# Patch embedding in two row halves and four groups of images, with the first attention work made ahead of the last group

## What was changed

The pixels of a pair of images now lie in partitions 0 to 47 or in partitions 64 to 111, and the transposed weights lie in both halves. The matmuls of two pairs alternate between the two halves of rows and write two PSUM banks. Even pairs come on SyncE's queue, odd pairs on ScalarE's, where the text comes behind the first odd pair and the attention's weights ahead of the last; the weights of later layers (slow_W, out_W and two biases) go to SyncE's queue. The weight transposes of the embedding are 32 matmuls in place of 16 transposes. Four images make a group with norm, transposes and copies of its own. The attention's weight products and the first image's queries stand ahead of the last group's embedding; the last group's transposes stand behind the first attention step. The splitting of the expert weights in high and low parts moves into the attention's steps 1 to 3, and out_W's transposes behind the attention. The scratch of the attention no longer shares memory with that of the embedding. The diff is cut to its core:

```diff
-        tokW_raw = embed("tokW_raw", [D, CHANNELS * PATCH * PATCH])
-        tokWT = embed("tokWT", [CHANNELS * PATCH, PATCH, D])
-        pixels = embed("pixels", [CHANNELS * PATCH, IMAGES * GRID * SIDE])
+        tokW_raw = embed("tokW_raw", [D, D * PATCH])
+        PIX = CHANNELS * PATCH
+        tokWT = embed("tokWT", [D + PIX, PATCH, D])
+        pixels = embed("pixels", [D + PIX, IMAGES // 2 * GRID * SIDE])
         cen0 = embed("cen0", [P, TILES, D])
         sq0 = embed("sq0", [P, TILES, D])
...
-            return x_both[:, :, P * g:P * g + P], ps[:, g, 0:3 * P].rearrange("p (u r) -> p r u", r=3)
+            return x_both[:, :, P * g:P * g + P], ps[:, 6 + g % 2, 0:3 * P].rearrange("p (u r) -> p r u", r=3)
+        PATCH_BANKS = (2, 4, 2, 4)
+        FOURS = IMAGES // 4
...
+        def load_pair(eng, q):
+            pix_v = pixels[:, :].rearrange("p (n i w) -> p n i w", n=IMAGES // 2, i=GRID)
+            for n in (2 * q, 2 * q + 1):
+                slot = q // 2 * 2 + n % 2
+                for k in range(CHANNELS):
+                    p0 = D * (q % 2) + PATCH * k
+                    eng.dma_start(pix_v[p0:p0 + PATCH, slot, :, :], x[n, k, :, :].rearrange("(i y) w -> y i w", y=PATCH))\
+                       .then_inc(ld_image[q], 16)
...
-            sp.dma_start(tokW_raw[:, :], tok_W).then_inc(ld_tok, 16)
-            pix_v = pixels[:, :].rearrange("p (n i w) -> p n i w", n=IMAGES, i=GRID)
-            for n in range(IMAGES):
-                for k in range(CHANNELS):
-                    sp.dma_start(pix_v[PATCH * k:PATCH * k + PATCH, n, :, :], x[n, k, :, :].rearrange("(i y) w -> y i w", y=PATCH))\
-                      .then_inc(ld_image[n // 2], 16)
+            sp.dma_start(tokW_raw[:, 0:PIX * PATCH], tok_W).then_inc(ld_tok, 16)
+            for qq in range(FOURS):
+                load_pair(sp, 2 * qq)
...
+            load_pair(act, 1)
+            hv = h[:, :, :].rearrange("p (q r) d -> p q r d", r=3)
+            tv = txt.rearrange("(q two) s d -> two s q d", two=2)
+            act.dma_start(hv[D:P, :, 0, :], tv[0, 0:D, :, :]).then_inc(ld_text, 16)
+            act.dma_start(hv[0:D, :, 1, :], tv[0, D:P, :, :]).then_inc(ld_text, 16)
+            act.dma_start(hv[:, :, 2, :], tv[1, :, :, :]).then_inc(ld_text, 16)
+            load_pair(act, 3)
+            load_pair(act, 5)
             act.dma_start(Wq_raw[:, :, :], Wq.rearrange("(h k) c -> k h c", k=D)).then_inc(ld_attn, 16)
             for half in range(2):
...
-            act.wait_ge(ld_moe, 9 * 16)
-            act.activation(W1s[:, :, :], W1_raw[:, :, :], ACT.Copy).then_inc(split_high, 1)
-            act.wait_ge(wr_set, 1)
-            act.activation(fsplit[:, :], fraw[:, :], ACT.Copy).then_inc(split_high, 1)
+            load_pair(act, 7)
...
+            def patch_deviations(qq):
+                act.wait_ge(patch_var, qq + 1)
+                t = slice(6 * qq, 6 * qq + 6)
+                act.activation(stat[:, 1, t], stat[:, 1, t], ACT.Sqrt).then_inc(patch_std, 1)
+            def take_even(g):
+                act.wait_ge(x_turned, g + 1)
+                to, source = taken(g)
+                act.activation(to, source, ACT.Copy).then_inc(x_taken_a, 1)
+            for qq in range(FOURS - 1):
+                patch_deviations(qq)
+                if qq:
+                    take_even(2 * qq - 2)
             act.wait_ge(wt_ready, 1)
-            act.activation(Nh[:, :, :], ps[0:D, 4, :].rearrange("p (m n) -> p m n", n=P), ACT.Copy, scale=SCALE).then_inc(split_high, 1)
-            act.wait_ge(var_ready, 1)
-            act.activation(stat[:, 1, :], stat[:, 1, :], ACT.Sqrt).then_inc(std_ready, 1)
+            act.activation(Nh[:, :, :], ps[0:D, 1, :].rearrange("p (m n) -> p m n", n=P), ACT.Copy, scale=SCALE).then_inc(split_high, 1)
             act.wait_ge(wt_ready, 2)
-            act.activation(WvT[:, :], ps[:, 7, 256:384], ACT.Copy).then_inc(split_high, 1)
-            act.activation(WoT[:, 0:8, :], ps[:, 6, :], ACT.Copy).then_inc(wt_evac, 1)
-            act.activation(WoT[:, 8:12, :], ps[:, 7, 0:256], ACT.Copy).then_inc(wt_evac, 1)
-            act.activation(WoutT[:, :, :], ps[:, 7, 384:512], ACT.Copy).then_inc(wt_evac, 1)
+            act.activation(WvT[:, :], ps[:, 3, 256:384], ACT.Copy).then_inc(split_high, 1)
+            act.activation(WoT[:, 0:8, :], ps[:, 2, :], ACT.Copy).then_inc(wt_evac, 1)
+            act.activation(WoT[:, 8:12, :], ps[:, 3, 0:256], ACT.Copy).then_inc(wt_evac, 1)
+            patch_deviations(FOURS - 1)
+            take_even(4)
...
+                if isinstance(s, int) and s == 0:
+                    take_even(6)
+                if isinstance(s, int) and s == 2:
+                    act.wait_ge(ld_moe, 9 * 16)
+                    act.activation(W1s[:, :, :], W1_raw[:, :, :], ACT.Copy).then_inc(split_high, 1)
+                    act.wait_ge(wr_set, 1)
+                    act.activation(fsplit[:, :], fraw[:, :], ACT.Copy).then_inc(split_high, 1)
...
-                last = tr(ps[0:CHANNELS * PATCH, px // 8, D * (px % 8):D * (px % 8) + D], tokW_raw[:, px:CHANNELS * 256:PATCH])
+                c0, row = D * (px % 8), tokW_raw[:, px:D * PATCH:PATCH]
+                for g in range(2):
+                    last = mm(ps[D * g:D * g + D, px // 8, c0:c0 + D], row, ident[0:D, 0:D])
             last.then_inc(tokw_ready, 1)
-            pe.wait_ge(tokw_evac, 2)
-            for q in range(8):
-                pe.wait_ge(ld_image[q], 2 * CHANNELS * 16)
+            def embed_images(qq):
+                wait(pe, patch_used, qq - 2)
+                for g in range(2):
+                    pe.wait_ge(ld_image[2 * qq + g], 2 * CHANNELS * 16)
                 for px in range(PATCH):
-                    c0 = 2 * GRID * SIDE * q + px
-                    last = mm(ps[:, 2 + q // 4, D * (q % 4):D * (q % 4) + D], pixels[:, c0:c0 + 127 * PATCH + 1:PATCH],
-                              tokWT[:, px, :], start=(px == 0), stop=(px == PATCH - 1))
-                if q % 4 == 3:
-                    last.then_inc(embed_ready, 1)
-            pe.wait_ge(ld_attn, 5 * 16)
-            for m in range(PAIRS):
-                for g in range(2):
-                    hd, c0 = 4 * (m // 2) + 2 * g + m % 2, P * m + D * g
-                    last = mm(ps[0:D, 4, c0:c0 + D], Wq_raw[:, hd, :], Wk_raw[:, :])
-            last.then_inc(wt_ready, 1)
-            for k in range(12):
-                for half in range(2):
-                    c0 = columns(block_at(k), half)
-                    mm(ps[D * half:D * half + D, 6 + k // 8, D * (k % 8):D * (k % 8) + D], Wo_raw[:, c0:c0 + 505:8], ident[0:D, 0:D])
-            mm(ps[:, 7, 256:384], Wv_raw[:, :, :], ident[0:D, 0:D].unsqueeze(1).to_broadcast([D, 2, D]))
-            pe.wait_ge(ld_slow, 7 * 16)
-            for c in range(2):
-                last = tr(ps[:, 7, 384 + D * c:448 + D * c], outW_raw[:, P * c:P * c + P])
-            last.then_inc(wt_ready, 1)
-            pe.wait_ge(split_high, 3)
+                    c0 = 2 * GRID * SIDE * qq + px
+                    for g in range(2):
+                        rows_ = slice(D * g, D * g + PIX)
+                        last = mm(ps[:, PATCH_BANKS[qq] + g, 0:D], pixels[rows_, c0:c0 + 127 * PATCH + 1:PATCH],
+                                  tokWT[rows_, px, :], start=(px == 0), stop=(px == PATCH - 1))
+                last.then_inc(embed_ready, 1)
+            def turn_images(qq):
+                pe.wait_ge(patch_norm, qq + 1)
+                wait(pe, x_taken_a, qq)
+                wait(pe, x_taken_v, qq)
+                for g in range(2 * qq, 2 * qq + 2):
+                    for i in range(3):
+                        last = tr(ps[:, 6 + g % 2, P * i:P * i + P], xn[:, 3 * g + i])
+                    last.then_inc(x_turned, 1)
+            def attention_weights():
+                pe.wait_ge(ld_attn, 5 * 16)
+                pe.wait_ge(tokw_evac, 2)
+                for m in range(PAIRS):
+                    for g in range(2):
+                        hd, c0 = 4 * (m // 2) + 2 * g + m % 2, P * m + D * g
+                        last = mm(ps[0:D, 1, c0:c0 + D], Wq_raw[:, hd, :], Wk_raw[:, :])
+                last.then_inc(wt_ready, 1)
+                pe.wait_ge(patch_used, 3)
+                for k in range(12):
+                    for half in range(2):
+                        c0 = columns(block_at(k), half)
+                        mm(ps[D * half:D * half + D, 2 + k // 8, D * (k % 8):D * (k % 8) + D], Wo_raw[:, c0:c0 + 505:8], ident[0:D, 0:D])
+                mm(ps[:, 3, 256:384], Wv_raw[:, :, :], ident[0:D, 0:D].unsqueeze(1).to_broadcast([D, 2, D])).then_inc(wt_ready, 1)
...
-            pe.wait_ge(wt_evac, 3)
-            pe.wait_ge(split_high, 4)
-            pe.wait_ge(norm_ready, 1)
-            for g in range(8):
...
-                    last = tr(ps[:, g, P * i:P * i + P], xn[:, 3 * g + i])
-                last.then_inc(x_turned, 1)
-            pe.wait_ge(x_taken_a, 4)
-            pe.wait_ge(x_taken_v, 4)
```

(153 more changed lines are left out.)

## The computation

```python
def _L0_tok_ref(x, W, b):
    patches = _patchify(x, PATCH)                      # (16, 64, 768)
    return jnp.einsum('bnk,ek->bne', patches, W) + b   # 64 features
...
def _L0_attn_ref(x, Wq, Wk, Wv, Wo):                   # 8 heads, one shared k and v
    q = jnp.einsum('bsc,oc->bso', x, Wq).reshape(b, s, H, KD).transpose(0, 2, 1, 3)
    k = jnp.einsum('bsc,oc->bos', x, Wk)
    v_conv = jnp.einsum('bsc,oc->bos', x, Wv)
    v = v_conv.reshape(b, s, KD)
    attn = jax.nn.softmax(jnp.einsum('bhsd,bdt->bhst', q, k) * scale, axis=-1)
    ctx = jnp.einsum('bhst,btd->bhsd', attn, v)
    ctx = ctx.transpose(0, 2, 1, 3).reshape(b, H * KD, s)
    out = jnp.einsum('bcp,oc->bop', ctx, Wo)
...
h = _L0_tok_ref(x, L0_tok_W, L0_tok_b)
h = jnp.concatenate([h, txt], axis=1)                  # (16, 192, 64)
h = h + _L0_attn_ref(_layernorm(h, axis=-1), L0_attn_Wq, ...)
h = h + _L0_ffn_ref(...)      # 8 experts, two kept
h = h + _L1_attn_ref(...)     # recurrent fast-weight attention
h = h + _L1_ffn_ref(...)      # half of the rows kept by rank
```

## Where the time went without the edit

| | |
|---|---|
| time, median of 3 (lowest to highest) | 1061.85 us (1061.52 to 1066.08) |
| the profiled execution: time, span | 1060.27 us, 1058.5 us |
| mean granted TensorE clock | 0.862 |
| PE, DVE, ACT, POOL busy in the span | 80%, 76%, 27%, 46% |
| embedding matmuls | 56.0 us busy, 256 records |
| HBM read | 5.71 MB |

### One profiled run, no edit

The page is one execution under the profiler, slowest core; times in us unless marked ns, Lnnn a source line. Parts: engine busy times, 40 slices in busy tenths (PEclk is TensorE's granted clock), DMA queues, the critical chain, the costliest instruction groups (busy, mean ns, idle before and its releaser), DMA issues. The chain is left out here.

```text
span 1058.5 us, 10621 instructions
## 1 busy us (share of the span) xinstructions
PE 846.7 (80%) x3626; PEld 531.4 (50%) x3626; DVE 806.6 (76%) x1059; ACT 283.7 (27%) x860; POOL 482.6 (46%) x200
## 2 busy tenths in 40 slices
PE   5988999965999067888888898987979797679473
PEld 5987777744444033444444554444535354345362
DVE  0235777756444828778999999999999999997687
ACT  0015766652444034332222112111110110000231
POOL 2000000010000027689999988977969696841101
PEclk9998999996999666788888988988889788999775
DMA  9600000000000000000000000000000000000001
GB/s 130 86 1 2 1 2 1 1 1 1 1 0 0 0 1 0 1 1 1 0 1 0 1 1 0 1 0 1 0 1 0 1 0 1 0 1 0 1 0 30
DMA packets 17618, 7.08 MB, mean 7 GB/s; under 512 B 10012, under 2 KB 17382, under 8 KB 17574
## 3 DMA queue, kind: packets, MB, share of 16 engines
q1 hardware_dynamic: 12960, 5.12, 3.6%
q10 hardware_dynamic: 4390, 1.24, 1.0%
q0 software_dynamic: 224, 0.14, 0.2%
HBM read 5.71 MB, written 0.79 MB: 6 GB/s over the span
## 5 line engine op out<-in xcount | busy, mean ns | idle before, releaser
L699 PE MATMUL ps<-prod,ident 128*128 128x384 f32 x816 | 312.0, 542 | 35.0 <-DVE prod L1321 35.0
L699 PEld LDWEIGHTS ps<-prod,ident 128*128 128x128 f32 x816 | 169.8, 213 | 185.9 <-issue 52.4
L417 POOL TENSOR_TENSOR prod<-keys 128x2304 f32<-128x2304 f32 (+2 forms) x45 | 203.4, 4534 | 57.2 <-DVE ps L1300 56.0
L1321 DVE TENSOR_TENSOR prod<-values,ps 128x1536 f32<-128x1536 f32 (+1 forms) x110 | 177.8, 1627 | 4.5 <-PE ps L699 3.9
L699 PE MATMUL ps<-slowT,xT 64*128 64x486 f32 (+3 forms) x224 | 95.9, 742 | 41.8 <-ACT beta L635 41.0
L425 POOL TENSOR_TENSOR prod<-keys,QE 128x1536 f32<-128x1536 f32 (+3 forms) x40 | 118.4, 2961 | 10.2 <-DVE ps L1334 10.1
L387 POOL MEMSET expert_mask<- 128x3072 f32 x1 | 2.7, 2657 | 226.3 <-DVE h L1184 226.3
L1300 DVE TENSOR_REDUCE ps<-prod 128x72 f32<-128x2304 f32 (+2 forms) x45 | 102.9, 2289 | 3.2 <-POOL prod L417 3.1
L408 POOL TENSOR_TENSOR keys<-exp_qk,relu_qk 128x384 f32<-128x384 f32 x16 | 15.9, 996 | 166.5 <-ACT beta L635 166.5
L549 ACT ACTIVATE probs<-ps,negmax 128x192 f32<-128x192 f32 x192 | 78.0, 419 | 45.0 <-DVE negmax L1155 44.4
L699 PE MATMUL ps<-xn,ident 128*128 128x384 f32 x208 | 73.2, 496 | 2.4 <-POOL xn L444 1.6
(11 more groups left out here) (202 smaller groups left out, 1330.4 us busy)
## 6 DMA issues: line engine op xcount, KB each, us to landing
pixels<-in_x_dram SPq DMA_DIRECT2D x48, 64.0 KB, 7.5
out_dram<-h SPq DMA_DIRECT2D x3, 256.0 KB, 2.6
W_raw<-in_L_ffn_W_dram SPq DMA_DIRECT2D x2, 256.0 KB, 3.9
h<-in_txt_dram ACTq DMA_DIRECT2D x2, 128.0 KB, 9.6
h<-in_txt_dram ACTq DMA_DIRECT2D x1, 256.0 KB, 19.2
W_sb<-in_L_ffn_W_dram SPq DMA_DIRECT2D x1, 256.0 KB, 4.4
tokW_raw<-in_L_tok_W_dram SPq DMA_DIRECT2D x1, 192.0 KB, 3.7
Wq_raw<-in_L_attn_Wq_dram ACTq DMA_DIRECT2D x1, 128.0 KB, 4.7
```

Of the source, the lines that this page charges most:

```text
L417: pool.tensor_tensor(GRAM_ROWS[m % 2][:, 0:n, :], KK[:, 3 * c:3 * c + n, :], by_unit(KK[:, t, :], n), ALU.mult).then_inc(gram_prod, 1)
L699: return pe.matmul(o, lhsT, rhs, start=start, stop=stop)
L1321: dve.tensor_tensor(by_width(SUM_ROWS[m % 3][:, 0:n, :]), by_width(UU[:, first:first + n, :]), over_width(weights[:, first:first + n, :]), ...
```

## Forecast, written ahead of the run

TensorE bounded the kernel up to the first row maximum, then transfers would; that maximum 33 us earlier, less about 4 us given back, made 29 us off: 1033 us, 8 times in 10 between 1021 and 1046 us.

## On the chip

Run time went down by 2.3%.

The changed kernel takes 1037.93 us (median of 4 runs, 1035.5 to 1041.53) against 1061.68 us of the kernel before (median of 4, 1060.97 to 1066.08). The ratio is 0.9772, with a 95% interval of 0.975 to 0.9795: 23.75 us less. The profiled execution took 1036.79 us, with a span of 1035.1 us against 1058.5.

What follows compares the result with a forecast made beforehand.

Steps and rivals of the forecast that it cites:

- The bound, TensorE up to the first row maximum, and the overlap: Start up to 89.25 us: TensorE bounds; overlapping row halves at 0.115 us a record take 256 embedding records from 56 to 29 us.
- Transfers become the limit: Embedding: roughly 4.2 MB at 115 GB/s need 37 us, so the last group of four images ends near 45 us.
- ScalarE held back by issuing its transfers, 4 us: Before its first square root ScalarE issues 32 transfers, blocking when the queue is full; norms piling up behind cost 4 us.
- The last group's bias and norm ahead of the first maximum, about 5 us: End of the start phase: the last group's bias and norm stand before the first row maximum, about 5 us.
- The first row maximum, the start of the first softmax, 33 us earlier: Start of the attention's softmax: the first row maximum comes near 56 us in place of 89.25, 33 us earlier.
- Given back, about 4 us: First attention steps: a quarter's transposes and copies, weight splitting and an extra table load cost about 4 us.
- The extra table load: First attention steps: one more table load, counted within the about 4 us given back, without a size of its own.
- No overlap leaves 12 us of gain: Embedding: if the row halves did not overlap, about 12 us of gain would remain, time 1050 us; no chance of its own.
- The clock over the whole attention, the way to be slower: Attention's 140 us at granted clock 0.77 throughout: about 40 us cost, near 1073 us; chance of slower overall 0.03.

## Looking back

### Why the prediction was right, and where its steps were not

The main cause of the measured outcome is that neighbouring matmuls of the embedding alternate between the two halves of TensorE's rows and overlap there. Matmuls that alternate between the halves take 0.113 us a record in place of 0.218; run one half after the other, with everything else of the change in place, they took 0.200 us and the kernel 1059.5 us. Put alone into the kernel before, the halves brought it from 1062.2 to 1041.7 us. So the halves are worth 20.5 to 21.6 us of the 23.75, and queues, groups and order together 2 to 4. The alternation also changes the PSUM bank from one matmul to the next, and no run parted the bank from the rows.

**The bound, TensorE up to the first row maximum, and the overlap: right.** The pace was foretold as 0.115 us a record from the attention's scores, and measured 0.113. That the halves overlap was a sound inference; that the two figures agree so closely is luck. The scores move 192 columns and were read where the kernel before had a granted clock of 1.00:

```profile
92.00:94.00 2.00, 1.02 (x10) 0.66 (x8) 2.00 (x5) 1.44 (x7) 0.00 (x0) 1.00 0.02 4
```

The embedding moves 64 columns, and by the paces in the last section most likely ran at the lower level, at which the same scores take 1.67 / 8 = 0.209 us (at 62.70 us in the changed kernel).

The Trainium skill, "TensorE: Matmul & The Clock Gate", section "The mechanism" (Part 3), states that a weight load overlaps a running matmul only when it is for another group of rows. By that rule a load for the same rows has to wait; the embedding agrees, with 0.218 us a record before the change and 0.200 with the alternation alone undone, against 0.113. Two other rows go beyond the rule. The transposes of Wo, the attention's output weights, all use the same 64 rows and one PSUM bank for 32 records at a time, and only alternate between the two halves of the output partitions; they take 3.12 / 47 = 0.066 us a record, and the weight products beside them, of the same shape but with one output half, 1.86 / 15 = 0.124. So matmuls that alternate between the output halves overlap too, on the same rows and without a change of bank. And the gate matmuls, which load 128 columns for 8 moving ones, take 0.21 us a record at the lower level, about as long as the embedding with its 64 moving ones did without alternation. If the embedding ran at that level, nearly all of a record's time is its load, and the loads of the two halves would have to run beside each other to reach 0.113; this is worked out from paces and was not tried by itself. The Trainium skill, "TensorEngine Tiling (Array Packing)", section "Theoretical Speedup", gives up to 2 for dimensions of at most 64; this case measured 0.218 / 0.113 = 1.93.

**Transfers become the limit: wrong.** The prediction divided 4.2 MB by 115 GB/s and let the last group of four images wait for its pixels until 37 us, so that it ended near 45. The 115 GB/s are a mean over 50 us that include idle ones; the changed kernel moved 5.67 MB in its first 36 us, 158 GB/s. TensorE lost only 4.04 us to pixels, in front of the second group; with all pixels on one queue the first maximum came no more than 2.9 us later. After that TensorE was bound by its own work, in series: embedding, the weight products, the first queries, the last embedding. The last group ended at 54 us, since the prediction left the work that stands ahead of it, 9.1 us (37.94 to 47.02), out of its chain. With the last group's embedding and norm put back ahead of the attention's first work it ended at 44.85 us (start 37.64, 7.21 long). So the prediction's 45 us fit TensorE's own work without those 9.1 us, by luck, and not a wait for transfers.

**ScalarE held back by issuing its transfers, 4 us: right in kind, wrong in worth.** Its first table load starts at 21.85 us, behind its transfers, and VectorE waited 3.06 us for that root. But TensorE had 4.04 us of waiting for pixels at the same time and went on to the second group; no such delay stands ahead of the first maximum. The prediction's reason, a full queue, is not shown: one issue of the kernel before took 5.78 us, and no run tells why. In the changed kernel ScalarE's 24 pixel transfers took 0.5 to 0.7 us each to issue, on average of a run of them.

**The last group's bias and norm ahead of the first maximum, about 5 us: right.** They took 5.8 us, from 54.08 to 59.85. With the last group put back in its plain place they left that spot, and the first maximum came 3.0 us earlier; but hardly any of that reached the end (1036.97 against 1037.93 us). Of the 3.0 us 2.0 went in one step of the attention, from the second to the third image, which ran at the lower granted clock (0.50 from 68 to 72 us) in that kernel.

**The first row maximum, the start of the first softmax, 33 us earlier: 29.4 us.** The terms that the prediction names, 45, 4 and 5 us, add up to 54 us and not to its 56; the other 2 us have no term. Against the measured 59.85 us, 9.1 us of work were missing, the 4 us of ScalarE and the 2 without a term were too many, and the norm was 0.8 longer. So the largest miss was in good part hidden by the others.

**Given back, about 4 us: 6.0 us.** The last group's transposes between first and second image cost 2.6 us, the split weights between fourth and fifth 1.9, of which the sixth regained 0.7; with rounding that makes 3.9 us in the attention, what the prediction had for all of it. The extra table load that it counted there did not come: ScalarE's last load, at 58.21 us, ended ahead of the first maximum, and no other follows in the attention. Another 2.7 us, for which the prediction had no term, went between the sixth image and the expert mask: 1.1 in the 24 transposes ahead of the expert layer's gates, which ran at a granted clock of 0.50, and 1.6 from there on, mostly in the gate matmuls, whose second half fell to the lower level (0.58) where before they had run at the higher; about 0.6 us came back later. The kernel before with only the row halves put in shows the same loss (248.2 - 108.1 = 140.1 us from the sixth image to the mask, 137.2 before the change; its gates took 6.9 us too), though it moves none of that work. So the loss does not come from the moved weights but goes with the clock at that moment, in one traced execution of each kernel; what sets the clock there was not tried.

**No overlap leaves 12 us of gain: wrong.** With the two halves one after the other 2.7 us were left. The first maximum was indeed 9.1 us earlier, but 6.5 us went in the attention's steps up to the sixth image, 2.6 more than in the changed kernel and with the granted clock at 0.50 for longer, and 2.7 from there to the expert mask.

**The clock over the whole attention, the way to be slower: it did not come.** The granted clock was 0.56 from 60 to 70 us, 0.93 from 70 to 80, and 1.00 from there, at the 94% busy of before.

So the forecast of 1033 us lies 4.9 us under the measured 1037.9, inside its range: the first maximum came 3.6 us later than foretold, and 2 us more were given back (together 5.6 by the two traces, which differ by 23.4 us where the medians differ by 23.75). The overlap, the main step, was right; the path up to the first maximum was not, and its misses partly cancelled.

### What to carry to other kernels

When a matmul contracts at most 64 rows and the time goes into loading weights, lay the data in two halves of partitions and let neighbours alternate between them: without the alternation the same placement brought next to nothing. When such a stretch gets shorter, list what else its engine does in series before the next stage, and take a transfer rate from a window in which the queues are full. An earlier start of a stage is not an earlier end, also because the clock that the stage is granted can differ: of 29.4 us at the first row maximum 23.4 reached the end, of 9.1 only 0.5.

### What the runs showed of the hardware

The column of the granted clock shows 1.00 up to 60 us in the changed kernel, yet the pace of known matmuls says otherwise. The four records of the first queries took 1.48 us at 43.31 us in the changed kernel, with 1.00 beside them, and 1.64 us at 61.44 us; the same four take 0.81 us in the attention at a granted clock of 1.00 (at 85.30 us). The window around the later one is granted the lower of the two levels (1.2 and 2.4 GHz):

```profile
42.00:44.00 2.00, 2.00 (x18) 1.00 0.00 0
...
62.00:64.00 2.00, 2.00 (x12) 0.50 0.00 0
```

So the column seems not to be reliable before the first change of clock that a trace records, and by their pace the first queries ran at the lower level. The embedding on either side of them kept one pace, 7.21 us a group at 9.46 us and 7.01 us for 62 records at 47.02 us, so it most likely ran at the lower level throughout, though TensorE was busy without a break; this was argued from paces and not tried. The Trainium skill, "TensorE: Matmul & The Clock Gate", warns under "Seeing it yourself" that the recorded clock events have been seen to be unreliable, which these rows bear out.

The gate matmuls are 0.11 us apart at a granted clock of 0.99 and 0.21 us where it has fallen (0.58 on average), in the middle of one unbroken run. TensorE had stood idle for 11.55 us ahead of the 24 transposes before them. In the kernel before it had stood idle for 11.82 us there, and the clock rose and stayed up through the gates (1.00 from 250 to 255 us): the same work, with nearly the same wait before it, met two different clocks.
